# Starting the chunk scan behind the first half of the triangular inverses, with the routing weights loaded once

## What was changed

The second half of the inverses becomes a generator: 14 of its 60 operations run ahead of the scan, the others are issued between the operations of the first 20 chunks, up to three in a chunk. The first half's buffer moves from `accT` to `xt` (whose content is stored in DRAM and comes back into `ht` for the last addition), so that `accT` can be zeroed for the scan earlier. The order of stores and loads on SyncE's queue changes with it. The routing weights are transposed once, stored as 40 rows of 128, and loaded into all partitions (20 KB in each); the product with `bd` and GpSimd's `wd` in each chunk go, and VectorE's product for the attention matrix reads the weights from SBUF. Semaphore names and unused constants are left out below.

```diff
@@ -45,6 +45,9 @@
 TB = 4
 TBW = NTOK // TB
 EARLY = 5
+FIRST = NC // 2
+AHEAD = 7
+BESIDE = 8
 LATER = {4 + 3 * k: EARLY + 1 + k for k in range(4)}
 LATE_ROOT = 13
 QG = 5
...
@@ -159,8 +162,9 @@
         Gam, bDC, wGam = (dec[:, k * 320:(k + 1) * 320].rearrange("p (c n) -> p c n", c=NC) for k in range(3))
         GamC = dec[:, 960:1600].rearrange("p (s c n) -> p s c n", s=2, c=NC)
         htf = ht[:, :, :].rearrange("p t n -> p (t n)")
-
-        systems = [x[:, 0:QG * C * C].rearrange("p (q n i) -> p q n i", q=QG, n=C) for x in (accf, htf)]
+        xtf = xt[:, :, :].rearrange("p t n -> p (t n)")
+
+        systems = [x[:, 0:QG * C * C].rearrange("p (q n i) -> p q n i", q=QG, n=C) for x in (xtf, htf)]
         Prod = dbuf[:, 1440:1440 + QG * C * C // 4]
 
@@ -169,6 +173,8 @@
         L_dram = nc.dram_tensor("L_scratch", [NC * SG * 4, C * C], F32, kind="Internal").ap()
         X_dram = nc.dram_tensor("X_scratch", [NC * SG * 4, C * C], F32, kind="Internal").ap()
         G_dram = nc.dram_tensor("G_scratch", [4, NTOK, 128], F32, kind="Internal").ap()
+        X1_dram = nc.dram_tensor("X1_scratch", [NR, D], F32, kind="Internal").ap()
+        W_dram = nc.dram_tensor("W_scratch", [TT * X, 128], F32, kind="Internal").ap()
         A_dram = nc.dram_tensor("A_scratch", [128, NC, SG * C], F32, kind="Internal").ap()
         P_dram = nc.dram_tensor("P_scratch", [NR, D], F32, kind="Internal").ap()
@@ -177,7 +183,8 @@
 
         rg = [x.rearrange("p (g i) -> p g i", g=SG) for x in (take(dbuf, 0, 256), take(accf, 5120, 256))]
-        wd = [x.rearrange("p (e i) -> p e i", e=X) for x in (take(dbuf, 256, 128), take(accf, 5376, 128))]
+        pT = accf[0:TT * X, 5376:5504]
+        weights = take(accf, 0, 5120).rearrange("p (t e c i) -> p t e c i", t=TT, e=X, c=4)
         ex = [take(dbuf, 384 + 256 * q, 256).rearrange("p (g i) -> p g i", g=SG) for q in range(4)]
         sq = [take(dbuf, 1440 + 512 * q, 512) for q in range(2)]
         at1 = [take(accf, 5504 + 256 * q, 256).rearrange("p (g i) -> p g i", g=SG) for q in range(2)]
@@ -199,8 +206,8 @@
         qtmp = take(wreg, 5632, 128)
         state4, sdec4 = (x.rearrange("p (s h e v) -> p s h e v", s=2, h=2, e=X) for x in (state, sdec))
-        core = htf.rearrange("p (t n) -> p t n", t=TT)
-        core_c = htf.rearrange("p (c n) -> p c n", c=NC)
+        core = xtf.rearrange("p (t n) -> p t n", t=TT)
+        core_c = xtf.rearrange("p (c n) -> p c n", c=NC)
         gate_h = hT[:, :, :].rearrange("p k n -> p (k n)").rearrange("p (c n) -> p c n", c=NC)
         gate_c = hT[:, :, :].rearrange("p k n -> p (k n)").rearrange("p (t n) -> p t n", t=TT)
         sqb = wreg[:, 0:512]
...
@@ -286,6 +293,7 @@
             sp.wait_ge(S["gate_mm"], NT)
             sp.dma_start(proj["wq"], io["wq"].rearrange("(k p) n -> p k n", p=128)).then_inc(S["wq_in"], 16)
             sp.wait_ge(S["x1_ok"], NT)
+            sp.dma_start(X1_dram.rearrange("(t p) n -> p t n", p=TP), xt[:, :, :]).then_inc(S["x1_st"], 16)
             for name in ("wv", "wg", "wo"):
                 sp.dma_start(proj[name], io[name].rearrange("(k p) n -> p k n", p=128)).then_inc(S["wvg_in"], 16)
@@ -303,6 +311,11 @@
             for h in range(4):
                 sp.dma_start(gw[32 * h:32 * h + 32], GW_dram[h].rearrange("(c i) n -> i c n", c=NC)).then_inc(S["gw_in"], 16)
+            sp.wait_ge(S["p_ok"], 2)
+            sp.dma_start(W_dram, pT).then_inc(S["w_in"], 16)
+            sp.wait_ge(S["w_in"], 16)
+            sp.dma_start(accf[:, 0:5120], W_dram.rearrange("(o r) n -> o (r n)", o=1).to_broadcast([128, 5120])).then_inc(S["w_in"], 16)
+
             def by_system(dram, hf):
                 return dram[hf * QG * 128:(hf + 1) * QG * 128, :].rearrange("(q p) n -> p q n", p=128)
@@ -316,6 +329,7 @@
             for t in range(TT):
                 sp.wait_ge(S["kq_ok"], t + 1)
                 sp.dma_start(by_head(KV_dram[:, :, 0:128], t), heads(kq[:, 0, t, :])).then_inc(S["kt_st"], 16)
+            sp.wait_ge(S["x1_st"], 16)
             for p in range(NC // 2):
                 q = p % 2
                 sp.wait_ge(S["lt_ok"], 2 * p + 2)
@@ -348,28 +362,36 @@
                                  A_dram[32 * h:32 * h + 32, bass.ds(g * 2, 2), :].rearrange("p c (g i) -> p (c g) i", g=SG))\
                         .then_inc(S[f"a_in{q}"], 16)
-            for t in range(TT):
+            def values_gates_out(t):
                 sp.wait_ge(S["z_ok"], 2 * TT + 2 * t + 1)
                 sp.dma_start(by_head(KV_dram[:, :, 128:256], t), heads(dbuf[:, (t % 2) * D:(t % 2 + 1) * D])).then_inc(S[f"v_st{t % 2}"], 16)
                 sp.wait_ge(S["z_ok"], 2 * TT + 2 * t + 2)
                 sp.dma_start(by_head(G_dram, t), gate[:, :, t * 128:(t + 1) * 128]).then_inc(S["g_st"], 16)
+
+            for t in range(BESIDE):
+                values_gates_out(t)
             inverses_out(0)
+            sp.wait_ge(S["kt_st"], 16 * TT)
+            for q in range(2):
+                sp.wait_ge(S[f"at_st{q}"], 16 * NC // 4)
+            sp.wait_ge(S["v_st0"], 16)
+            sp.wait_ge(S["zeros"], 1)
+            for q in range(2):
+                load_keys_values(q, q)
+            sp.wait_ge(S["x_st"], 16)
+            for q in range(2):
+                load_inverses(q, q)
+            for t in range(BESIDE, TT):
+                values_gates_out(t)
+            for q in range(2):
+                load_attention(q, q)
+            for q in range(2):
+                sp.wait_ge(S[f"v_st{q}"], 16 * TT // 2)
             sp.wait_ge(S["g_st"], 16 * TT)
             for h in range(4):
                 sp.dma_start(gate_h[32 * h:32 * h + 32], G_dram[h].rearrange("(c i) n -> i c n", c=NC)).then_inc(S["g_in"], 16)
-            sp.wait_ge(S["kt_st"], 16 * TT)
-            for q in range(2):
-                sp.wait_ge(S[f"v_st{q}"], 16 * TT // 2)
-                sp.wait_ge(S[f"at_st{q}"], 16 * NC // 4)
-            sp.wait_ge(S["zeros"], 1)
-            for q in range(2):
-                load_keys_values(q, q)
-                load_inverses(q, q)
-                load_attention(q, q)
-            inverses_out(1)
-            sp.wait_ge(S["x_st"], 32)
-
-            with sp.Fori(0, NC // 4 - 1) as j:
+
+            def next_pairs(j):
                 for q in range(2):
                     c, g = j * 4 + (2 * q + 1), j * 2 + q
                     sp.wait_ge(S["u_mm1"], c + 1)
@@ -378,9 +400,17 @@
                     load_keys_values(g + 2, q)
                     sp.wait_ge(S["o_mm1"], c + 1)
                     load_attention(g + 2, q)
+
+            with sp.Fori(0, FIRST // 4 - 1) as j:
+                next_pairs(j)
+            inverses_out(1)
+            sp.wait_ge(S["x_st"], 32)
+            with sp.Fori(FIRST // 4 - 1, NC // 4 - 1) as j:
+                next_pairs(j)
+            sp.dma_start(ht[:, :, :], X1_dram.rearrange("(t p) n -> p t n", p=TP)).then_inc(S["x1_in"], 16)
             for t in range(NT):
                 sp.wait_ge(S["out_ok"], t + 1)
-                sp.dma_start(io["out"][t * TP:min((t + 1) * TP, N), :], xt[0:min(TP, N - t * TP), t, :]).then_inc(S["out_st0"], 16)
+                sp.dma_start(io["out"][t * TP:min((t + 1) * TP, N), :], ht[0:min(TP, N - t * TP), t, :]).then_inc(S["out_st0"], 16)
             sp.wait_ge(S["out_st0"], 16 * NT)
 
@@ -424,14 +454,11 @@
                     pool.wait_ge(S["d_mm"], c - 1)
                 nc.gpsimd.tensor_tensor(rg[c % 2], gw[:, c, 0:SG][:, :, None].to_broadcast([128, SG, C]),
                                         f["le"][:, None, :].to_broadcast([128, SG, C]), ALU.mult).then_inc(S["rg_ok"], 1)
-                if c >= 2:
-                    pool.wait_ge(S["kk_mm"], c - 1)
-                nc.gpsimd.tensor_tensor(wd[c % 2], gw[:, c, 16:16 + X][:, :, None].to_broadcast([128, X, C]),
-                                        f["eye"][:, None, :].to_broadcast([128, X, C]), ALU.mult).then_inc(S["wd_ok"], 1)
             weighted_decay(NC - 2)
             weighted_decay(NC - 1)
-            pool.wait_ge(S["x_st"], 16)
+            pool.wait_ge(S["at_ok"], NC)
             nc.gpsimd.memset(accf[:, 0:5120], 0.0).then_inc(S["zeros"], 1)
+            pool.wait_ge(S["z_mm"], 4 * TT)
             def decay_state(c, hh):
                 pool.wait_ge(S[f"s_ok{hh}"], c + 1)
@@ -605,6 +632,8 @@
             for t in range(TT):
                 silu(0, t)
             roots(0)
+            act.wait_ge(S["sm_mm"], TT + 1)
+            nc.scalar.activation(pT, psum[0:TT * X, 3, 0:128], ACT.Copy).then_inc(S["p_ok"], 1)
             for t in range(EARLY):
                 silu(1, t)
                 transposed(0, 2 * t)
@@ -880,12 +909,9 @@
                     hh, s_ = hp // 2, hp % 2
                     for h2 in range(2):
                         part, at_ = slice(64 * h2, 64 * h2 + 64), 64 * s_ + 32 * h2
-                        nc.tensor.matmul(psum[at_:at_ + 32, KWB[c % 3], hh * 64:hh * 64 + 64], kqT[part, 1, c, hp, :], kqT[part, :, c, hp, :],
```

(70 more changed lines are left out.)

## The program it belongs to

```python
scores = softmax(h @ Wgate); rw, sel = top_k(scores, 2); rw = rw / sum(rw)
w_full = zeros(B, L, 4).at[..., sel].set(rw)          # routing weights
q, k = l2norm(silu(h @ Wq)), l2norm(silu(h @ Wk)); v = silu(h @ Wv)
def step(S, x):                                       # S: expert, head, 64 x 64
    qt, kt, vt, bt, gt = x
    S = S * exp(gt)[..., None, None]
    kv = einsum('bhk,ebhkv->ebhv', kt, S)
    delta = (vt[None] - kv) * bt[..., None]
    S = S + kt[None, :, :, :, None] * delta[..., None, :]
    return S, einsum('bhk,ebhkv->ebhv', qt * scale, S)
_, o = scan(step, zeros, xs)
core = einsum('ble,eblhv->blhv', w_full, o)
core = core * rsqrt(mean(core * core) + 1e-5) * o_norm_weight * silu(h @ Wg)
out = x1 + core.reshape(B, L, 512) @ Wo
```

## The kernel as it stood

| What | Value |
|---|---|
| Median of the runs | 1309.37 us |
| The profiled execution: its time / its span | 1306.53 us / 1304.6 us |
| Busy over the span: TensorE, VectorE, ScalarE, GpSimd | 89%, 65%, 37%, 41% |
| Construction loop and first projections | about 817 to 914 us |
| First half of the inverses (VectorE) | 914.2 to 978 us |
| Second half of the inverses (VectorE) | 978.8 to about 1042 us |
| First loads of keys, inverses and attention are issued | 1003.9 to 1021.1 us |
| First solve of the scan (TensorE) | 1044.56 us |
| Last stage | from about 1258 us |
| VectorE's six operations of a chunk, 1080 to 1240 us, mean of one | 425, 482, 425 ns for each half, 678 ns for the new state, 224 ns for the output |

### One profiled run, no edit

How to read it: one execution, slowest core, us unless ns; L and a number is a source line. 1 busy time by engine, 2 the same in 40 slices (tenths; PEclk the granted TensorE clock), 3 DMA queues, 4 the chain that set the end, 5 groups by cost and what they waited for, 6 DMA issues and landing times.

```text
span 1304.6 us, 25739 instructions
## 1 busy us (share of the span) xinstructions
PE 1166.2 (89%) x8142; PEld 541.0 (41%) x8142; DVE 844.0 (65%) x1522; ACT 488.9 (37%) x1044; POOL 536.9 (41%) x695
## 2 busy tenths in 40 slices
PE   6899999999999979999999999987893089999978
PEld 3323333333333334444444645554341055555544
DVE  4556666666666620445463553699999967888886
ACT  1145554555554521113122234652210055555531
POOL 1277777777777710000000000598001066767620
PEclk9999999999999989999999899989896599999989
DMA  5488888888888851300000133379328243344401
GB/s 203 139 259 257 259 259 277 261 260 257 258 264 257 252 209 43 129 0 1 1 0 1 59 94 88 60 171 204 103 79 195 50 127 74 73 80 81 80 13 67
DMA packets 210898, 180.78 MB, mean 139 GB/s; under 512 B 146079, under 2 KB 171935, under 8 KB 210818
## 3 DMA queue, kind: packets, MB, share of 16 engines
q1 hardware_dynamic: 183458, 92.24, 26.1%
q0 software_dynamic: 25920, 84.96, 21.1%
q10 hardware_dynamic: 1440, 2.62, 0.5%
HBM read 150.50 MB, written 29.27 MB: 138 GB/s over the span
## 4 chain that ended last, share of the span: by engine, by line
PE 55%; DVE 15%; DMA 13%; issue 10%; POOL 3%; ACT 2%; DVEq 1%; SPq 0%; POOLq 0%; ACTq 0%
DMA arena<-P_scratch,arena 11%; PE psum L816 8%; PE psum L821 8%; DVE arena L1337 5%; PE psum L746 4%; PE psum L990 4%; PE psum L845 4%; PE psum L959 4%; PE psum L1007 4%; PE psum L976 3%; PE psum L792 3%; POOL arena L409 3%; PE psum L1051 3%; PE psum L721 3%; DVE accT L1339 2%
## 5 line engine op out<-in xcount | busy, mean ns | idle before, releaser
L409 POOL DMA_INDIRECT arena<-P_scratch,arena x324 | 308.7, 953 | 109.3 <-issue 86.8
L746 PE MATMUL psum<-arena 128*128 128x512 f32 x648 | 310.9, 616 | 19.5 <-DVE arena L1138 18.1
L1138 DVE TENSOR_TENSOR arena<-psum,arena 128x512 f32<-128x512 f32 x324 | 218.6, 690 | 146.4 <-DMA arena<-P_scratch,arena 127.1
L506 ACT ACTIVATE arena<-arena 128x512 f32<-128x512 f32 x324 | 202.0, 629 | 212.4 <-DVE arena L1138 204.6
L746 PEld LDWEIGHTS psum<-arena 128*128 128x128 f32 x648 | 113.8, 191 | 217.9 <-DVE arena L1138 125.3
L425 POOL TENSOR_TENSOR arena<-arena,fixed 128x256 f32<-128x256 f32 x20 | 13.4, 671 | 322.1 <-DMA arena<-GW_scratch 322.1
L845 PE MATMUL psum<-arena,hT 128*128 128x512 f32 x280 | 127.1, 614 | 4.0 <-ACT arena L630 4.0
L816 PE MATMUL psum<-arena 128*128 128x512 f32 x240 | 108.0, 593 | 0.6 <-ACT arena L525 0.6
L821 PE MATMUL psum<-arena,hT 128*128 128x512 f32 x240 | 107.9, 592 | 0.0
L959 PE MATMUL psum<-accT,arena 64*32 64x256 f32 x1280 | 55.0, 393 | 55.2 <-DVEq L1373 53.7
L439 POOL TENSOR_TENSOR arena<-accT,arena 128x512 f32<-128x512 f32 x79 | 82.3, 1042 | 40.0 <-DVEq L1373 38.4
(11 more groups left out here) (206 smaller groups left out, 1523.1 us busy)
## 6 DMA issues: line engine op xcount, KB each, us to landing
arena<-ea_T SPq DMA_DIRECT2D x27, 768.0 KB, 6.2
arena<-P_scratch,arena POOLq DMA_INDIRECT x324, 3.8
KV_scratch<-arena SPq DMA_DIRECT2D x20, 256.0 KB, 2.5
L_scratch<-arena SPq DMA_DIRECT2D x20, 256.0 KB, 3.6
A_scratch<-arena SPq DMA_DIRECT2D x20, 256.0 KB, 4.3
arena<-KV_scratch SPq DMA_DIRECT2D x80, 64.0 KB, 1.9
accT<-X_scratch SPq DMA_DIRECT2D x80, 64.0 KB, 2.1
accT<-A_scratch SPq DMA_DIRECT2D x80, 64.0 KB, 2.2
```

The costliest lines, as they stand in the source:

```text
L409: nc.gpsimd.indirect_dma_start(pg[:, k % PGN, :], None, P_dram, bass.IndirectOffsetOnAxis(ap=srci[:, k:k + 1], axis=0)).then_inc(landed[k ...
L506: nc.scalar.activation(rl[:, k % RLN, :], pg[:, k % PGN, :], ACT.Relu).then_inc(S["relu_ok"], 1)
L746: nc.tensor.matmul(psum[:, k % RB, :], ea[:, k // LAST % 2, (k % LAST) * TP:(k % LAST + 1) * TP], a["w1e"], start=True, stop=True).then_in ...
L1138: nc.vector.tensor_tensor(pg[:, slot, :], psum[:, k % RB, :], pg[:, slot, :], ALU.add)\
```

## Expected

VectorE was taken to set the pace around the change, with the zeroing and loads gating the scan. The sum -42 + 52.6 - 9 - 5 + 9 - 2 = +4 us gave 1313 us, range 1297 to 1328.

## Measured

The kernel needs nearly the same time, 0.47% less.

The changed kernel takes 1303.81 us (median of six runs, 1301.59 to 1305.30) against 1309.15 us before, a ratio of 0.9953 with a 95% interval of 0.9941 to 0.9966: 5.3 us faster, where 4 us slower was forecast. The profiled execution took 1301.59 us, its span is 1299.8 us.

What follows compares the result with a forecast made beforehand.

Steps and rivals of the forecast that it cites:

- what gates the scan: Scan start: zeroing behind the last projection (4.4 us), then loads (8 us); first solve near 1002 instead of 1044.6, minus 42 us.
- its 14 operations: Second half of the inverses, first seven steps: they fit into the wait for the zeroing and loads.
- The shared chunks: Scan, some 15 chunks: the other 46 operations go three to a chunk, making them VectorE-bound at 8 us or more.
- 52.6 - 9 - 5 + 9 = 47.6 us: Shared chunks: 52.6 us of operations put back, 9 absorbed, 5 hidden in slow first chunks, 9 added by the SBUF conflict.
- The 9 us put down as absorbed: Shared chunks: VectorE idles only about 0.6 us in a chunk, so about 9 us of the 52.6 us are absorbed.
- The 5 us for slow first chunks: Start of the scan: the first chunks, slow before (23 us for 3.2), hide behind VectorE, saving 5 us more.
- The conflict on SBUF: Shared chunks: SBUF-only operations go from 0.42 to 0.83 us while GpSimd works; 0.6 us a chunk, 9 us in all.
- Two microseconds of gain: Construction loop: dropping the product per chunk relieves GpSimd and TensorE, but VectorE paces and its product reads SBUF: minus 2 us.

## Looking back

### Why the prediction was wrong

**The cause of the result.** The kernel became 5.3 us faster because the scan starts 52.7 us earlier, counted from the start of the second half of the inverses to the first new state (69.0 us before, 16.3 after), while the second half, spread over the first 15 chunks, lengthens these by only 44.2 us (81.7 to 125.9). With the whole second half put back ahead of the scan, and all else as changed, the two stretches were 69.0 and 81.9 us again and the kernel took 1308.2 us, the time of the kernel before. The overlap is thus worth 5 to 8 us: 0.0041 and 0.0056 of the time before for the two measurements of the changed kernel, and 0.0059 between two kernels that have the product in each chunk back, one with the overlap and one without.

**The step that failed: what gates the scan.** The prediction had the zeroing of the scan's buffers wait for the last projection, with the loads of keys and inverses 8 us behind it, and so a first solve near 1002 us, 42 us earlier than before. In the changed program the zeroing stands ahead of that wait: it ran at 917.06 us, more than 60 us before it was needed. The first solve came at 994.7 us, 50 us earlier in position and, as the graph layer ran 2.4 us longer in this execution, 52.7 us by the lengths. What ended last ahead of it was VectorE: its 14 operations until 992.2 us, which the prediction took to be hidden, then the state product and the residual, which ended at 994.6. In all four profiled executions with the 14 operations ahead and the early zeroing (the changed kernel twice, the one with the products put back, the one with the lighter decay) it is this residual that released the first solve. The way of the first half's inverses through DRAM, a store of 9.0 us and then the loads, ended at about 994 by an estimate from its rows, less than 1 us sooner, so fewer operations ahead would hardly have brought the scan forward; no run tried it. With the zeroing moved behind the last projection, as the prediction had it, the first solve came 6.0 us later; it was released by a load of inverses, 8.0 us behind the end of the zeroing, just as long as the prediction had allowed; the kernel then took 1307.5 us, 3.7 and 6.9 us above the two measurements of the changed kernel. So this step explains 4 to 7 of the 9 us between forecast and result. Some 3 us more lie in the last projection: it ended 9.8 us behind the start of the second half before, and 6.5 us in that kernel.

**The shared chunks.** That they take 8 us or more, with VectorE as their busiest engine, was right: 8.4 us each, VectorE busy 92%. Their price was put at 52.6 - 9 - 5 + 9 = 47.6 us and measured as 44.2 us. It is made up otherwise than forecast. VectorE's busy time in the 15 chunks rose by 53.3 us (62.9 to 116.2) and its idle time fell by 9.1 us (18.8 to 9.7). The 9 us put down as absorbed thus came true by luck: VectorE idled 1.25 us in a chunk and not 0.6 (the prediction's own window, 34 us in some 37 chunks, gives 0.9), and half of it stayed idle. The 5 us for slow first chunks are not seen in this stretch. That 46 operations of 59.7 us added only 53.3 us of busy time is mostly that records of neighbouring operations overlap a little and that one of the 46 ran ahead of the first new state.

**The conflict on SBUF.** It was put at 9 us; the 46 operations took 59.7 us among GpSimd's work and 51.2 us alone, 8.5 us more. With GpSimd's decay cut to 8 of 64 columns in these chunks, they took 53.2 us and the 15 chunks 120.6 us in place of 125.9. GpSimd pays too: its decay took 1.04 us on average before, and 1.50 us in these chunks, up to 2.07 us beside a long operation, in a chunk where it has the slack (busy 61%). The Trainium skill, page "SBUF — State Buffer", section "SBUF: two separate sides", calls it an exclusive lock between the two engines, contended for by a VectorE operation with two SBUF inputs and a GpSimd operation that reads SBUF, where "the other fully blocks". The traces agree: the same VectorE operation takes 0.42 us alone and 0.83 us beside GpSimd, and operations with one input in PSUM keep their 0.42 us in both.

**The construction loop.** Two microseconds of gain were forecast from taking a third of GpSimd's operations and TensorE's product out; the loop took 86.2 us before and 86.7 us after, which is within the spread between executions. VectorE is busy in 80 of them, its product with the weights now reads SBUF and takes 0.52 us on average (0.63 us and more in about half of the chunks) where it took 0.42 from PSUM, and the end of the loop waits for the stores of the products in both kernels. With the products put back the kernel was no slower (1298.4 us, against 1303.8 and 1300.6 us in two measurements of the changed kernel). Whether the routing part costs 1.5 to 4 us or nothing stays open.

**The sum.** Forecast: -42 + 47.6 - 2 = +4. Measured by stages: -52.7 + 44.2 + 0.5, and some +0.8 in the later chunks and the last stage, is -7.2 us in one execution of each, -5.3 us in the medians. The two large terms nearly cancel, so an error of 10.7 us in the first turned the sign; the other two were off by 3.4 and 2.5 us in opposite directions.

### What to carry to other kernels

Work moved under a busy loop is priced by the idle time of the engine that it moves to, plus what its neighbours then block: here 60 us of operations fitted into 44 us, and the profit was the small difference of two large terms. In such a sum, read the order of waits and instructions in the new program line by line for what releases the loop, since that one term was off by 10 us; and read the releaser of the first instruction in the trace, since here two ways to it ended within a microsecond of each other. Taking work off engines that do not pace a loop gave nothing, and moving an operand from PSUM to SBUF can put the pacing engine into conflict with GpSimd.

### What was not expected of the hardware

A single measurement of half a per cent misled: the same changed kernel came out at ratios 0.9953 and 0.9938 to the kernel before on two occasions (1303.8 and 1300.6 us), and executions of it lay between 1298.6 and 1305.7 us.

The granted clock of TensorE fell to 0.84 on average over the shared chunks, between 1.2 and 2.4 GHz, where TensorE was busy 70% of the time, and was back at 1.00 (2.4 GHz) in the later ones, where it was busy 95%. VectorE's idle time, 9.7 of 125.9 us, bounds what a full clock could have saved there; no run shows whether it would have saved any.

In the construction loop the clock was 0.92 to 0.96 in the three executions with the product in each chunk and 0.80 to 0.86 in the five without it, at the same length of the loop: less work on TensorE went with a lower clock and no time was won.
